# Reordering one rounding, two gelus and a weight remainder in an eight-core four-layer linear-attention kernel

**Trace summary.** The page is one execution under the profiler, slowest core; times in us unless marked ns, Lnnn a source line. Parts: engine busy times, 40 slices in busy tenths (PEclk is TensorE's granted clock), DMA queues, the critical chain, the costliest instruction groups (busy, mean ns, idle before and its releaser), DMA issues. The chain is left out here.

```text
span 1471.1 us, 23839 instructions; the slowest of 8 cores (1462.9 to 1471.1 us)
## 1 busy us (share of the span) xinstructions
PE 1358.4 (92%) x7302; PEld 1172.0 (80%) x7302; DVE 930.9 (63%) x1789; ACT 923.3 (63%) x1530; POOL 709.6 (48%) x555
## 2 busy tenths in 40 slices
PE   5898999999998999999988999999888899997797
PEld 5887988887878988888878888878676788776696
DVE  5567777853676778834686778635643567666531
ACT  1696766665986586576876766657535676647221
POOL 2543565556443655546534565565533684324511
PEclk9799999999999999999999999999989999999899
DMA  7110000000110000000200000000030433230000
GB/s 223 52 55 18 1 1 1 1 1 1 51 37 1 1 1 1 1 0 9 62 19 1 1 1 1 1 1 22 17 133 1 121 124 108 86 115 5 1 1 15
DMA packets 16082, 47.59 MB, mean 32 GB/s; under 512 B 1220, under 2 KB 7244, under 8 KB 13144
## 3 DMA queue, kind: packets, MB, share of 16 engines
q1 hardware_dynamic: 15960, 46.07, 10.2%
HBM read 45.52 MB, written 0.55 MB: 31 GB/s over the span
## 5 line engine op out<-in xcount | busy, mean ns | idle before, releaser
L634 POOL TENSOR_TENSOR h_l<-hf,h_h 128x512 fp32r<-128x512 f32 (+3 forms) x232 | 270.8, 1181 | 136.9 <-ACT h_h L792 136.9
L789 ACT ACTIVATE hf<-ps,prm 128x512 f32<-128x512 f32 (+3 forms) x232 | 148.2, 639 | 238.9 <-PE ps L934 137.6
L928 PE MATMUL ps<-x_h,whi 128*128 128x512 f32 (+3 forms) x464 | 179.4, 389 | 13.8 <-ACT h_h L792 9.1
L962 PE MATMUL ps<-h_h,whi 128*128 128x512 f32 (+3 forms) x464 | 171.5, 372 | 0.0
L929 PE MATMUL ps<-x_h,wlo 128*128 128x512 f32 (+3 forms) x464 | 170.9, 371 | 0.0
L963 PE MATMUL ps<-h_h,wlo 128*128 128x512 f32 (+3 forms) x464 | 170.3, 369 | 0.0
L1131 DVE RECIPROCAL V<-V 128x512 f32<-128x512 f32 (+3 forms) x50 | 150.4, 3013 | 6.9 <-POOL V L606 2.6
L792 ACT ACTIVATE h_h<-ps,prm 128x512 fp32r<-128x512 f32 (+3 forms) x232 | 147.1, 634 | 0.0
L966 PE MATMUL ps<-h_l,whi 128*128 128x512 f32 (+3 forms) x464 | 133.7, 369 | 0.0
L934 PE MATMUL ps<-x_l,whi 128*128 128x512 f32 (+3 forms) x464 | 129.7, 371 | 0.9 <-DVE x_l L1164 0.8
L122 PE MATMUL ps<-x_h,whi 128*128 128x512 f32 (+4 forms) x316 | 116.5, 371 | 5.2 <-DVE x_h L1010 3.0
(11 more groups left out here) (360 smaller groups left out, 3400.7 us busy)
## 6 DMA issues: line engine op xcount, KB each, us to landing
xcur<-in_wmoe SPq DMA_DIRECT2D x9, 1024.0 KB, 5.2
stage_b<-in_wl SPq DMA_DIRECT2D x16, 320.0 KB, 3.1
wide<-in_wmoe SPq DMA_DIRECT2D x5, 1024.0 KB, 4.8
xt<-in_x SPq DMA_DIRECT2D x8, 512.0 KB, 9.2
stage_b<-in_wl SPq DMA_DIRECT2D x16, 256.0 KB, 2.7
xcur<-in_wf SPq DMA_DIRECT2D x4, 1024.0 KB, 7.9
wide<-in_wmod SPq DMA_DIRECT2D x2, 1536.0 KB, 14.1
stage_a<-in_wl SPq DMA_DIRECT2D x4, 768.0 KB, 6.2
```

Of the source, the lines that this page charges most:

```text
L634: pool.tensor_tensor(h_l[:, n % R_HH, 0:w], hf[:, n % R_HF, 0:w], h_h[:, n % R_HH, 0:w].bitcast(F32), ALU.subtract).then_inc(s["h_l_s"], 1)
L789: act.activation(hf[:, n % R_HF, 0:w], ps[:, n % R_BANK, 0:w], ACT.Gelu_apprx_tanh, bias=vec(L, "b1", n))
L928: pe.matmul(ps[:, n % R_BANK, 0:w], wh, x_h[:, r, k, 0:w], start=k == 0, stop=False)
L962: pe.matmul(ps[:, 2 + c, 0:w], wh, h_h[:, n % R_HH, 0:w], start=n == 0, stop=False)
```

**Timings so far.**

- time, median of 3: 1474.45 us (1471.72 to 1474.98)
- profiled execution: 1472.62 us
- its span, slowest core (5): 1471.1 us; the other cores 1462.9 to 1468.0 us
- TensorE busy: 1358.4 us (92%)
- VectorE busy: 930.9 us (63%)
- ScalarE busy: 923.3 us (63%)
- GpSimd busy: 709.6 us (48%)
- mean granted clock: 0.974 on core 5, 0.983 to 0.989 on the others

**Reference program.**

```python
for i in range(NUM_BLOCKS):                       # 4 layers, x is 4096 x 256
    residual = x
    q = x @ Wq[i] + bq[i];  k = x @ Wk[i] + bk[i];  v = x @ Wv[i] + bv[i]
    Q = jax.nn.elu(q) + 1.0;  K = jax.nn.elu(k) + 1.0
    KV = jnp.einsum('nsh,nsh->nh', K, v, precision='highest')
    Ksum = jnp.sum(K, axis=1)
    Z = 1.0 / (Q * Ksum[:, None, :] + 1e-06)
    V = Q * KV[:, None, :] * Z
    a = jax.nn.gelu(V @ Wo[i] + bo[i])
    a = jax.nn.gelu(a)
    x = _ln(a + residual, ln1_s[i], ln1_b[i])
    residual = x
    h = jax.nn.gelu(x @ W1[i] + b1[i])            # 1024 wide: 8 blocks of 128
    f = jax.nn.gelu(h @ W2[i] + b2[i])
    x = _ln(f + residual, ln2_s[i], ln2_b[i])
```

**Change tried.** Three moves; nothing is computed that was not computed before. The second rounding of the value of tile 1 (ScalarE), and its remainder (GpSimd), go from the end of the prologue to behind hidden block 1 of turn 0. In turn 0 the two gelus of the attention of tile 1 go from behind hidden block 4 to behind block 3, and its turning to tokens from step 5 to step 6. In the last layer GpSimd takes the remainder of weight part 5 after all units' remainders, no longer ahead of unit 7's. (The lines on `high` in VectorE's projection are written differently and give the same order.)

```diff
-            at = (3, 5, 9) if j == 0 else (0, 4, 6)
+            at = (3, 6, 9) if j == 0 else (0, 4, 6)
             return {(n, step): j + 1 for n, step in zip(at, ("product", "tokens", "channels"))}
 
         def gelus_after(j):
-            return 4 if j == 0 else 1
+            return 3 if j == 0 else 1
...
         def values_in(L, j):
 
-            if j + 2 >= len(tiles(L)):
-                return []
-            return [(j + 2, 0, 6), (j + 2, 1, 7)] if j == 0 else [(j + 2, 0, 3), (j + 2, 1, 7)]
+            steps = [(1, 1, 1), (2, 0, 6), (2, 1, 7)] if j == 0 else [(j + 2, 0, 3), (j + 2, 1, 7)]
+            return [x for x in steps if x[0] < len(tiles(L))]
...
                 if L and u == 2:
                     norm_b(L - 1, END)
-                if 0 < u < NL - 2:
+                if 0 < u < ahead(L)[1]:
                     split_rest(L, u - 1)
                 if u == END:
-                    split_rest(L, 6)
+                    for t in range(ahead(L)[0], 7):
+                        split_rest(L, t)
                     denominators(L, 0)
                     split_rest(L, 7)
                     denominators(L, 1)
...
                 v_low(L, 0, 1)
                 norm_a(L, 0)
                 v_low(L, 1, 0)
-                v_low(L, 1, 1)
...
                 evac_norm_a(L, 0)
-                v_high(L, 1, 1)
...
                 if u < 4:
                     high(L, u + 2)
-                if u == 3:
-                    high(L, 6)
+                if u in (3, 4):
+                    high(L, u + 3)
                 if u == 4:
-                    high(L, 7)
                     high(L, END)
```

**Outcome.** New time over old: 0.9933, so faster.

The changed kernel takes 1465.57 us (median of 4, 1462.56 to 1466.53) against 1474.72 us (now the median of 4), 9.2 us less by the medians. The ratio is 0.9933, 95% interval 0.9907 to 0.9958, so 0.67% faster. The profiled execution's spans are 1453.5 to 1465.0 us over the cores (before: 1462.9 to 1471.1 us).

What follows compares the result with a forecast made beforehand. The prediction took TensorE, busy 92% of the span, to bound the kernel. It summed 2.7 + 1.2 us (last layer's projections) + 4 us (turn 0, four layers) = 7.9 us, giving 1466.5 us, range 1462.5 to 1471 us.

Steps and rivals of the forecast that it cites:

- The last layer's remainder: Last layer's projections: TensorE's wait for unit 7's remainder goes, 2.7 us, plus 1.2 us for part of the slow stretch.
- The value's rounding: Start of turn 0, TensorE's wait for hidden block 0: 0.5 us comes back in three layers, 0.1 us in the last.
- The attention's turning back to channels 1.0 us sooner: Turn 0, every layer: channel turnings about 1.0 us sooner, the start's 0.5 us included, despite a new wait of about 1.8 us.
- The clock inside turn 0: Turn 0 over four layers: fewer slow-clock stretches may add some tenths of a us to the 4 us.
- The other side: Waits reborn at channel turnings and GpSimd's remainders 6, 7 cost 1.5 us a turn: 1476 us; within 0.2% 0.10, slower 0.03.

**Why the prediction was right, and where it was sized wrong.**

The main cause: TensorE, which sets the end, stood idle for three reasons that were only the order of other engines' lists, and the change took out a part of that idle time along with slow clock that followed it: 2.5 us of wait and 1.4 us of slow clock in the last layer's projections, about 1.05 us of waits in turn 0 of each of the first three layers and 1.4 us of slow clock over the three, and 1.7 us in turn 0 of the last. By these stages of the traces two thirds came from turn 0 of the four layers and one third from the last layer's projections. By the times, the kernel with the turn's moves alone was 0.42% faster (6.2 us), with all of it 0.67% (9.2 us by the medians). The forecast was 7.9 us (1466.5 us); 1465.57 us was measured.

- **The last layer's remainder, forecast at 3.9 us: right.** GpSimd subtracted a weight part that was late, ahead of a remainder that TensorE needed, and TensorE waited 2.77 us. With that order changed alone, the stretch from unit 6 to the attention product fell from 25.84 to 21.94 us (mean of eight cores), 3.9 us. One core without a slow clock had 24.42 us before: so 2.5 us are the wait itself and on average 1.4 us the clock, against 2.7 and 1.2 forecast. The difference in the wait is that the next one, for the value, grew from 2.2 to 2.4 us. That the clock's part came out so close is partly luck: over the five profiled kernels that keep the 2.77 us wait it averages 1.1 us, for the clock fell on 27 of their 40 cores and not on seven of every eight. The kernel's time with this part alone was too scattered to show it (0.9991, interval 0.9962 to 1.0021), and so is the 0.25% left between the two timed kernels; the stage in the traces shows it.
- **The value's rounding, forecast at 0.5 us a turn and 0.1 us in the last layer: right in kind, two sizes off.** ScalarE rounded the second half of a value ahead of hidden block 0, which TensorE waited for. Moved alone it shortened turn 0 from 20.5 to between 20.15 and 20.2 us in the first three layers, 0.35 us, and by 0.5 us in the last. The forecast for the last layer was read from a core whose TensorE was already slowed just ahead of the turn: there the wait for hidden block 0 is 0.95 us, on undisturbed cores 1.45 us. Over four layers the two misses cancel (1.55 against 1.6 us).
- **The attention's turning back to channels 1.0 us sooner, by earlier gelus: right, with the wait that replaces the old one in another place.** Turn 0 became 1.05 us shorter where the clock was full, 20.5 to 19.46 us. The removed wait of 1.94 us at the turning to tokens came back in part, as 1.12 us for the remainder of hidden block 6, which GpSimd makes, and 0.08 us more at the channel turnings. The forecast put about 1.8 us at the channel turnings alone; their sum is 1.51 us, and most of it ends at GpSimd, whose deviation (for the attention's norm) stands ahead of that remainder. The Trainium skill's "PSUM — Partial Sum Buffer", section "Engine vs sequencer instructions", calls the queues of ScalarE, VectorE and GpSimd strict FIFO; the rows agree: the deviation runs from 145.10, remainder 6 only from 145.92.
- **The clock inside turn 0, forecast at "some tenths": the step that was mis-sized.** Before, 11 of 24 turns in the first three layers lasted 21.5 instead of 20.5 us, as the granted clock fell to near half speed after the 1.94 us wait; after the change none did. That is 11 × 1.0 us over 8 cores, 1.4 us, and it is most of the gap between the forecast's 4 us for the turns and the 6.3 us by which the four turns shortened in the profiles. Nearly all of the rest is the last layer's turn, 1.7 us shorter where 1.0 us was forecast; between cores with a full clock it went from 24.96 to 23.78 us, 1.2 us. That the slow stretches come from that wait was tested: with nothing but 14 dummy turnings put into it, TensorE's chain stayed as long, all 24 turns lasted 20.5 us, and the kernel was 1.6 us faster (ratio 0.9989, interval 0.9979 to 0.9999).
- **The other side, reborn waits that draw the clock down at 1.5 us a turn: it came in the last layer alone, and smaller.** The waits of 1.12 and 0.39 us did not draw the clock down in any of the 24 turns of the first three layers, nor in the 48 of two kernels with parts of the change. In the last layer they are 1.18 and 0.65 us, and the clock was at half speed right behind them on 5 of 8 cores, in these three kernels together on 14 of 24. With the turn's moves alone, cores with no other slow stretch near took 24.51 to 24.66 us for that turn where the clock fell and 23.78 to 23.80 us where it did not, so it costs about 0.8 us there and not 1.5. It ate none of the gain: before, the clock fell in that turn on 6 of 8 cores.

What the change left: the turning to tokens at step 6 was itself a loss. With the gelus early and the turning kept at step 5, TensorE waits 0.71 us for the sum, but everything behind it comes sooner, turn 0 lasts 19.0 us in the first three layers, no clock falls behind the last layer's shorter waits, and the kernel takes 1460.45 us (ratio 0.9899). The gelus and the rounding earned the gain; the later step gave part of it back.

The last layer's prologue takes 12.4 us on some cores and up to 14.2 us on others, and it goes with the clock: 12.41 to 12.43 us wherever the granted clock was full throughout, in 12 of 64 prologues over eight kernels, and 12.63 us or more in all the others. In the changed kernel no core had the full clock there (mean 13.60 us, before 13.15 us), so up to 1.2 us is left in that stage. Open stays why the clock holds on some cores and not on others with the same waits.

**What to carry to other kernels.**

Where every engine runs a list in order, ask of each wait of the bounding engine not only what ended it but what stood ahead of that instruction in its engine's list and was not needed yet; moving such work behind cost at most 0.2 us of a later wait here. Do not let the bounding engine arrive later at the head of a chain of fixed length just so that it need not wait there: here the wait came back at the chain's end and larger, 1.12 and 0.39 us against 0.71 and 0.28 us. And price a wait of TensorE with the slow clock that can follow it, taken as a share over all cores and repeats of the stage, not from one core.

**What the runs showed of the hardware that was not expected.**

In the first three layers a single wait of 1.94 us ahead of the turning to tokens was followed by a slow stretch in 34 of 72 turns (three kernels that have it, eight cores, three layers), each time at a cost of 1.0 us; in the five kernels that split it, shorten it or fill it (the longest wait from there to the turn's end is then about 1.1 us) none of 120 turns had one. The cost of the clock came as all or nothing per turn, and half a microsecond on average was hidden in it. It was uneven over the layers for the same wait: 4 of 24 turns in the first layer, 30 of 48 in the second and third; why stays open.

Splitting the wait was no safeguard in the last layer. A wait of 2.24 us there was followed by a slow stretch in 9 of 24 turns, the two waits of 1.18 and 0.65 us in 14 of 24, and none of 16 turns had one behind it where the wait was filled or was shortened to 0.3 us at the channel turnings. Filling idle time with dummy matmuls paid for itself: 1.6 us over the kernel (interval 0.01 to 0.21%) with no wait of the chain shortened.
